# Graph layer with eleven split blocks in group 0 and its first 16 tiles in a new order

## Chip, cores, metric

The kernel runs on one core of one Trainium2 chip. Its time is device time in microseconds (us) of one execution. Engines are named by what the profile calls them: TensorE (PE), VectorE (DVE), ScalarE (ACT), GpSimd (POOL), and SyncE (SP), whose queue issues all loads and stores.

## What is computed

```python
def reference(x, adj):            # x 8192x128, adj 8192x8192, float32
    h = jnp.maximum(_layernorm(x, axis=-1), 0.0)
    msg = jnp.matmul(adj.T, h)
    inv_deg = 1.0 / adj.sum(axis=0)
    inv_deg = jnp.where(jnp.isinf(inv_deg), 0.0, inv_deg)
    return x + msg * inv_deg[:, None]
```

So there is one product of 8192x8192 by 8192x128 with the layer-normed rows, column sums of adj (the degrees), and a division.

## The kernel before

**Tiling.** adj has 64 row tiles of 128 rows. Its 8192 columns are taken in four groups of 2048, each of 16 blocks of 128 columns. A group runs over all 64 tiles: a head of 4 (i is None), then ten chunks of 6 (i = 0 to 9); tile n of the text is the n-th of its group, so tile 16 is the first of chunk i = 2. Each tile is one load of 1 MiB into one of six slots (adj_raw).

**Two ways to multiply a block.** A *split* block is rounded by ScalarE to fp32r (adj_hi, round_adj, L354), VectorE subtracts to get the rest (adj_lo, split_adj, L534), and TensorE multiplies three products, h_hi by adj_hi, h_low by adj_hi, h_hi by adj_lo, in up to three matmuls each (one for each PSUM bank of 512 columns, L729). adj_hi, adj_lo and h_fixed have three slots, free when TensorE has finished the tile (multiplied). A *whole* block is multiplied in fp32 with adj as the weights and h plus a column of ones moving (L705), two matmul instructions a block; the ones give its degree. Group 0 has 10 split and 6 whole blocks, the others 12 and 4.

**Degrees of split blocks.** GpSimd adds the first ones (2 blocks in group 0, 4 in the others; L278, adj_raw into deg_pool, both SBUF) and VectorE the other eight (L552, 1024 columns, the sum in PSUM).

**h in group 0.** x is loaded in parts (x_landed). For chunk i + 1 and i + 2, ScalarE in chunk i sums rows (L323), squares (L331), normalises (L340), rounds h (L346) and copies hi and lo of a tile for TensorE (h_fixed, fix_h, L359). VectorE makes the variance (L518), the negative mean (L513) and the low part of h (chunk_h_lo, L524). GpSimd makes rstd by a power (L285) and the shift (L288), in chunk_scale, which in the loop stands after its addition of tile k = 0. The negative mean of chunk i + 2 overwrites what the shift of chunk i + 1 reads, so it waits for it (shift_ready, L512). In the loop of VectorE (first_iteration) the variance and the negative mean stand between the subtraction and the addition of k = 0 and k = 1. The first four tiles' h is made by VectorE alone (head_relu), chunks 0 and 1 have their statistics from VectorE too.

**Order.** Each engine's program is written by hand and runs in order; semaphores tie them. GpSimd's addition waits in group 0 only for the load (L267), in the other groups also for VectorE's addition of the tile before (L270). TensorE takes a tile's whole blocks first, then hi, then lo, and starts with 22 warm-up products (L801). At the end of a group the sums are copied, the degrees turned, and VectorE divides (inverse, finish_block), in groups 1 to 3 between the steps of the next group's first tiles; for the last group all of it stands at the end.

## Time and profile before

| | us |
|---|---|
| median of 3 runs (lowest, highest) | 795.32 (795.28, 795.84) |
| the profiled execution | 795.22 |
| its span, first to last instruction | 793.4 |
| TensorE busy | 784.8 |
| VectorE busy | 771.7 |
| GpSimd busy | 575.0 |
| ScalarE busy | 524.8 |

The busy times come from the page of the profiled execution, which also shows the granted TensorE clock at its full level in all 40 slices and 277 MB moved at 349 GB/s. A busy share says how full an engine is over the span; which engine sets the pace in a stretch is read from the timelines. Starts are counted from the span's start. Neighbouring instructions of one engine overlap a little in the records, so what an instruction costs in a row of them is the distance to the next one's start.

### The profile page before, as it was taken

What the parts mean: (1) busy time and instruction counts of PE and PEld (TensorE: products, weight loads), DVE (VectorE), ACT (ScalarE), POOL (GpSimd) and SP (SyncE); (2) the same over time, 40 slices, a digit from 0 to 9 for tenths busy, and PEclk for the clock granted to TensorE, in tenths of its full rate; (3) what the DMA queues carried; (4) which work ended last, traced back from release to release, by engine and by line L of the source; (5) the groups of instructions that cost most, each with busy time, mean ns of one, the idle gap of its engine ahead of it and who ended that gap; (6) DMA issues with size and microseconds to landing.
All of it is one profiled execution on the core that took longest, in us unless ns stands there. A gap on an engine that the chain in (4) does not pass through costs nothing.

```text
span 793.4 us, 14954 instructions
## 1 busy us (share of the span) xinstructions
PE 784.8 (99%) x4744; PEld 693.0 (87%) x4744; DVE 771.7 (97%) x684; ACT 524.8 (66%) x859; POOL 575.0 (72%) x284
## 2 busy tenths in 40 slices
PE   8899999999999999999999999999999999999997
PEld 8899999999988888888888888888888888888886
DVE  7899999999999999999999999999999999999997
ACT  4898888886765655665576556556667665665562
POOL 4443544443276889999959669999996768999993
PEclk9999999999999999999999999999999999999999
DMA  9999999999999999999999999999999999999991
GB/s 344 404 402 379 373 360 341 345 340 339 344 331 353 339 376 365 363 365 359 356 344 339 342 329 407 358 348 365 349 377 337 341 344 349 397 366 361 352 340 53
DMA packets 51806, 277.23 MB, mean 349 GB/s; under 512 B 4352, under 2 KB 18432, under 8 KB 19008
## 3 DMA queue, kind: packets, MB, share of 16 engines
q1 hardware_dynamic: 51776, 276.84, 95.5%
q8 instruction: 17, 0.28, 0.1%
q14 instruction: 13, 0.11, 0.0%
HBM read 272.63 MB, written 4.19 MB: 349 GB/s over the span
## 4 chain that ended last, share of the span: by engine, by line
PE 89%; DVE 3%; DMA 3%; issue 2%; ACT 1%; SPq 0%; ACTq 0%; DVEq 0%
PE sums L729 59%; PE sums L705 29%; DMA adj_raw<-in_adj_dram 3%; DVE sums L552 2%; DVE adj_lo L534 1%; DVE x_sb L576 1%; PE sums L760 1%; ACT adj_hi L354 0%; PE sums L775 0%; ACT h_all L331 0%; ACT h_all L340 0%; SPq L205 0%; ACT h_fixed L359 0%; SPq L219 0%; ACT h_all L323 0%
## 5 line engine op out<-in xcount | busy, mean ns | idle before, releaser
L278 POOL TENSOR_TENSOR deg_pool<-deg_pool,adj_raw 128x512 f32<-128x512 f32 (+1 forms) x252 | 542.0, 2151 | 148.5 <-DMA adj_raw<-in_adj_dram 60.1
L354 ACT ACTIVATE adj_hi<-adj_raw 128x1536 fp32r<-128x1536 f32 (+1 forms) x256 | 366.8, 1433 | 251.1 <-PE sums L729 232.5
L534 DVE TENSOR_TENSOR adj_lo<-adj_raw,adj_hi 128x1536 fp32r<-128x1536 f32 (+1 forms) x256 | 444.1, 1735 | 10.4 <-ACT adj_hi L354 8.1
L729 PE MATMUL sums<-adj_hi,h_fixed 128*128 128x512 f32 (+1 forms) x1536 | 411.4, 401 | 0.7 <-ACT h_fixed L359 0.6
L705 PEld LDWEIGHTS sums<-h_all,adj_raw 128*128 128x128 f32 x2304 | 292.0, 191 | 20.6 <-issue 1.7
L729 PEld LDWEIGHTS sums<-adj_hi,h_fixed 128*128 128x128 f32 x1536 | 265.5, 189 | 43.5 <-ACT h_fixed L359 1.1
L552 DVE TENSOR_TENSOR sums<-adj_raw,sums 128x1024 f32<-128x1024 f32 x248 | 301.9, 1217 | 0.0
L705 PE MATMUL sums<-h_all,adj_raw 128*128 (+1 forms) x2304 | 298.4, 275 | 1.9 <-ACT adj_hi L354 1.9
L729 PE MATMUL sums<-adj_lo,h_fixed 128*128 128x512 f32 (+1 forms) x768 | 211.6, 382 | 0.1
L729 PEld LDWEIGHTS sums<-adj_lo,h_fixed 128*128 128x128 f32 x768 | 139.9, 188 | 29.2 <-DVE adj_lo L534 0.6
L359 ACT ACTIVATE h_fixed<-h_all 128x256 fp32r (+1 forms) x256 | 101.9, 402 | 0.8 <-DVE h_all L524 0.8
L285 POOL TENSOR_TENSOR rstd<-var_eps,minus_half 128x6 f32<-128x6 f32 x10 | 15.8, 1583 | 44.3 <-DVE var_eps L518 41.6
L340 ACT ACTIVATE h_all<-x_sb,shift,rstd (+1 forms) x60 | 24.1, 480 | 0.0
L331 ACT ACTIVATE h_all<-x_sb,neg_mean (+1 forms) x48 | 18.5, 387 | 0.0
L323 ACT ACTIVATE h_all<-x_sb (+1 forms) x48 | 14.1, 295 | 0.0
L576 DVE SCALAR_TENSOR_TENSOR x_sb<-sums,inv_used,x_sb 128x128 f32<-128x128 f32 x50 | 13.8, 339 | 0.0
L524 DVE TENSOR_TENSOR h_all<-h_all,h_rounded 128x768 f32 (+2 forms) x11 | 10.8, 977 | 1.8 <-ACT h_rounded L346 1.8
L275 POOL COPY deg_pool<-adj_raw 128x512 f32<-128x512 f32 (+1 forms) x4 | 5.6, 1397 | 8.6 <-DVE deg_dve L549 7.8
L384 ACT ACTIVATE split_sums<-sums 128x512 f32<-128x512 f32 (+1 forms) x12 | 6.3, 580 | 7.9 <-PE sums L729 7.9
L775 PE MATMUL sums<-identity,split_sums 128*128 128x128 f32 x46 | 11.1, 274 | 0.3 <-ACT split_sums L384 0.3
L396 ACT ACTIVATE deg_seen<-sums 128x128 f32<-128x128 f32 x34 | 8.9, 277 | 3.3 <-PE sums L760 3.3
L288 POOL TENSOR_TENSOR shift<-neg_mean,rstd 128x6 f32<-128x6 f32 x10 | 10.2, 1024 | 0.8
(43 smaller groups left out, 120.1 us busy)
## 6 DMA issues: line engine op xcount, KB each, us to landing
adj_raw<-in_adj_dram SPq DMA_DIRECT2D x256, 1024.0 KB, 5.9
out_dram<-x_sb SPq DMA_DIRECT2D x3, 1024.0 KB, 8.6
x_sb<-in_x_dram SPq DMA_DIRECT2D x3, 768.0 KB, 12.1
...
x_sb<-in_x_dram SPq DMA_DIRECT2D x1, 0.5 KB, 9.4
```

Source lines behind the costliest of these rows:

```text
L278: nc.gpsimd.tensor_tensor(part, part, adj_cols, ALU.add).then_inc(pool_added, 1)
L285: nc.gpsimd.tensor_tensor(rstd[:, :], var_eps[:, :], minus_half[:, :], ALU.pow).then_inc(rstd_ready, 1)
L323: last = nc.scalar.activation(h_all[:, t0 + k, 0:D], x_sb[:, t0 + k, :], ACT.Copy, accum_out=row_sum[:, k:k + 1])
L331: last = nc.scalar.activation(h_all[:, t0 + k, 0:D], x_sb[:, t0 + k, :], ACT.Square, bias=neg_mean[:, k:k + 1], accum_out=square_sum[:, k: ...
L340: last = nc.scalar.activation(h_all[:, t0 + k, 0:D], x_sb[:, t0 + k, :], ACT.Relu, bias=shift[:, k:k + 1], scale=rstd[:, k:k + 1])
L354: nc.scalar.activation(adj_hi[:, s, 0:split_cols(g)], adj_raw[:, slot(g, i, k, RAW), 0:split_cols(g)], ACT.Copy).then_inc(hi_ready, 1)
L359: nc.scalar.activation(h_fixed[:, slot(g, i, k, RING), :, :], h_parts[:, tile_of(i, k), :, 0:D], ACT.Copy).then_inc(fixed_ready, 1)
L534: nc.vector.tensor_tensor(adj_lo[:, s, 0:cols], adj_raw[:, raw, 0:cols], adj_hi[:, s, 0:cols].bitcast(F32), ALU.subtract).then_inc(lo_read ...
L552: nc.vector.tensor_tensor(part, adj_cols, part, ALU.add).then_inc(deg_added, 1)
L576: return nc.vector.scalar_tensor_tensor(out=x_sb[:, rows, :], in0=total, scalar=inv_used[:, b:b + 1], in1=x_sb[:, rows, :], op0=ALU.mult, ...
L705: mm = nc.tensor.matmul(sums[:, WHOLE_BANK0 + j // PER_BANK[g], w:w + SUM_W], adj_raw[:, raw, c:c + P], h_all[:, t, 0:SUM_W], start=first ...
L729: mm = nc.tensor.matmul(sums[:, SPLIT_BANK0 + b, 0:w], weights, moving[:, s, c:c + w], start=first and p == 0, stop=last and p == 2, skip_ ...
```

## The change

Group 0 gets 11 split and 5 whole blocks. GpSimd adds 3 blocks there instead of 2, so VectorE still adds 8. The whole blocks are spread over two PSUM banks as 3 and 2, and so finish_whole and copy_whole run once for each bank, in every group.

The first 16 tiles (head, i = 0 and i = 1) are written out anew for every engine. The head's h is made in two halves; the first half's rounding goes straight into h_fixed. TensorE there takes the whole blocks as soon as a tile has landed, before it is rounded, and the warm-up is 14 products. x is loaded in smaller parts. VectorE's additions are put behind later subtractions. In this stretch (and in i = 9) GpSimd's addition waits for the subtraction of its tile.

In the loop, i = 2 to 8, GpSimd's addition waits for the load and for VectorE's addition of the tile before, at k = 5 also for the low part of h. VectorE's variance and negative mean now stand in front of the subtraction of k = 0 and k = 1. chunk_scale is unchanged and still follows GpSimd's addition of k = 0; the negative mean still waits for shift_ready.

The diff, cut to its core (iteration_1 of ScalarE is like iteration_0; the head helpers only split loops in two):

```diff
-    SPLIT = (10, 12, 12, 12)
+    SPLIT = (11, 12, 12, 12)
...
-    PER_BANK = tuple(w // WHOLE_BANKS for w in WHOLE)
+    PER_BANK = tuple((-(-w // 2), w // 2) for w in WHOLE)
...
-    POOL_BLOCKS = (2, 4, 4, 4)
+    POOL_BLOCKS = (3, 4, 4, 4)
...
-    x_parts = [0, HEAD, HEAD + RAW, HEAD + 3 * RAW, HEAD + 5 * RAW, HEAD + 7 * RAW, TILES]
-    stretches = [(1, 3), (3, 5), (5, ITERS - 2)]
+    HALF = HEAD // 2
+    x_parts = [0, HEAD] + [HEAD + RAW * n for n in (1, 2, 3, 5, 7, ITERS)]
+    stretches = [(2, 3), (3, 5), (5, ITERS - 2)]
...
+        def wait_fixed(eng, g, i, k):
+            if g == 0 and i is None and k < HALF:
+                eng.wait_ge(head_lo_ready, 1)
+            else:
+                eng.wait_ge(fixed_ready, unit(g, i, k) + 1 - HALF)
+        def whole_bank_sums(g, b):
...
-            reload(0, None, 1, 3)
+            reload(0, None, 1, HEAD)
             load_x(2)
-            reload(0, None, 3, HEAD)
-            reload(0, 0, 0, RAW // 2)
+            reload(0, 0, 0, 2)
             load_x(3)
-            reload(0, 0, RAW // 2, RAW)
+            reload(0, 0, 2, RAW)
+            load_x(4)
             reload(0, 1, 0, RAW)
             for n, (i0, i1) in enumerate(x_stretches):
...
-                pool.wait_ge(adj_landed[slot(g, i, k, RAW)], 16 * uses(g, i, k))
-                if g > 0:
+                if g == 0 and (i is None or isinstance(i, int)):
+                    pool.wait_ge(lo_ready, unit(g, i, k) + 1)
+                else:
+                    pool.wait_ge(adj_landed[slot(g, i, k, RAW)], 16 * uses(g, i, k))
                     wait_back(pool, deg_added, g, i, k, 1)
+                    if g == 0 and k == RAW - 1:
+                        wait_chunk(pool, h_ready, i + 1)
...
-            pool.wait_ge(head_var_ready, 1)
-            nc.gpsimd.tensor_tensor(rstd[:, 0:HEAD], var_eps[:, 0:HEAD], minus_half[:, 0:HEAD],
-                                    ALU.pow).then_inc(head_step, 1)
-            for k in range(HEAD):
+            for n in range(2):
+                half = slice(n * HALF, (n + 1) * HALF)
+                pool.wait_ge(head_var_ready, n + 1)
+                nc.gpsimd.tensor_tensor(rstd[:, half], var_eps[:, half], minus_half[:, half],
+                                        ALU.pow).then_inc(head_rstd_ready, 1)
+            add_degrees(0, None, 0)
+            chunk_scale(0)
+            for k in range(1, HEAD):
                 add_degrees(0, None, k)
-                if k == 2:
-                    chunk_scale(0)
-            with pool.Fori(0, ITERS - 1) as i:
+                if k == HEAD - 1:
+                    chunk_scale(1)
+            for k in range(RAW):
+                add_degrees(0, 0, k)
+            for k in range(RAW):
+                add_degrees(0, 1, k)
+                if k == 0:
+                    chunk_scale(2)
+            with pool.Fori(2, ITERS - 1) as i:
...
-                nc.scalar.activation(whole_sums[:, :, 0:PER_BANK[g] * SUM_W], whole_bank_sums(g),
-                                     ACT.Copy).then_inc(whole_copied, 1)
+                for b in range(WHOLE_BANKS):
+                    nc.scalar.activation(whole_sums[:, b, 0:PER_BANK[g][b] * SUM_W], whole_bank_sums(g, b),
+                                         ACT.Copy).then_inc(whole_copied, 1)
...
+            def iteration_0():
+                for k in range(RAW):
+                    round_adj(0, 0, k)
+                    if k == 0:
+                        wait_chunk(act, h_ready, 0)
+                    fix_h(0, 0, k)
+                    if k == 1:
+                        act.wait_ge(x_landed[3], 16)
+                        sum_rows(2, 0, RAW // 2)
+                    if k == 2:
+                        wait_scale(act, shift_ready, 1)
+                        normalise(1, 0, RAW // 2)
+                    if k == 3:
+                        normalise(1, RAW // 2, RAW)
+                    if k == 4:
+                        wait_chunk(act, relu_ready, 1)
+                        round_h(1)
+                        sum_rows(2, RAW // 2, RAW)
+                    if k == 5:
+                        wait_scale(act, mean_ready, 0)
+                        sum_squares(2, 0, RAW)
...
+            act.wait_ge(head_relu_ready, 1)
+            nc.scalar.activation(h_fixed[:, 0:HALF, 0, :], h_all[:, 0:HALF, 0:D],
+                                 ACT.Copy).then_inc(head_hi_ready, 1)
             round_adj(0, None, 0)
             act.wait_ge(relu_ready, 1)
-            round_h(None)
+            nc.scalar.activation(h_rounded[:, 0:HALF, :], h_all[:, HALF:HEAD, 0:D],
+                                 ACT.Copy).then_inc(rounded_ready, 1)
+            round_adj(0, None, 1)
             wait_chunk(act, h_ready, None)
-            fix_h(0, None, 0)
-            for k in range(1, HEAD):
-                round_and_fix(0, None, k)
+            round_and_fix(0, None, 2)
             act.wait_ge(shift_ready, 1)
-            normalise(0)
+            normalise(0, 0, RAW // 2)
+            round_and_fix(0, None, 3)
+            normalise(0, RAW // 2, RAW)
             act.wait_ge(relu_ready, 2)
             round_h(0)
-            act.wait_ge(x_landed[2], 16)
-            first_iteration(0, True, True)
+            iteration_0()
+            iteration_1()
...
+            def second_half_lo():
+                dve.wait_ge(rounded_ready, 1)
+                nc.vector.tensor_tensor(h_all[:, HALF:HEAD, SUM_W:SUM_W + D], h_all[:, HALF:HEAD, 0:D],
+                                        h_rounded[:, 0:HALF, :].bitcast(F32),
+                                        ALU.subtract).then_inc(h_ready, 1)
...
+                b0 = SPLIT[g]
+                for bank in range(WHOLE_BANKS):
+                    blocks = PER_BANK[g][bank]
+                    whole = bank_sums(bank).rearrange("p (j w) -> p j w", w=SUM_W)
+                    def reciprocals(to):
+                        step(nc.vector.reciprocal(to, whole[:, :, D]))
+                    inverse(reciprocals, b0, blocks)
+                    for j in range(blocks):
+                        last = finish_block(g, b0 + j, whole[:, j, 0:D])
+                    b0 += blocks
...
-                    split_adj(0, i, k)
-                    if next_h and k == 0 and not (isinstance(i, int) and i == 0):
+                    if next_h and k == 0:
                         variance(i + 1)
                     if later_h and k == 1:
                         negative_mean(i + 2)
+                    split_adj(0, i, k)
                     add_degrees(0, i, k)
...
+            dve.wait_ge(x_landed[0], 16)
+            head_moments(0)
+            head_variance(0)
+            head_subtract(0)
+            head_moments(1)
+            head_relu(0, head_relu_ready)
+            head_variance(1)
+            head_subtract(1)
+            dve.wait_ge(head_hi_ready, 1)
+            head_lo(h_fixed[:, 0:HALF, 1, :], h_fixed[:, 0:HALF, 0, :]).then_inc(head_lo_ready, 1)
+            head_lo(h_all[:, 0:HALF, SUM_W:SUM_W + D], h_fixed[:, 0:HALF, 0, :])
+            head_relu(1, relu_ready)
             split_adj(0, None, 0)
-            add_degrees(0, None, 0)
             dve.wait_ge(x_landed[1], 16)
             chunk_stats(0)
-            split_adj(0, None, 1)
             dve.wait_ge(stats_ready, 1)
             chunk_moments()
+            head_scale(0)
+            split_adj(0, None, 1)
+            add_degrees(0, None, 0)
+            second_half_lo()
+            split_adj(0, None, 2)
             add_degrees(0, None, 1)
-            head_scale(0)
-            split_adj(0, None, 2)
-            add_degrees(0, None, 2)
+            split_adj(0, None, 3)
             dve.wait_ge(x_landed[2], 16)
             chunk_stats(1)
-            split_adj(0, None, 3)
+            chunk_h_lo(0)
+            split_adj(0, 0, 0)
             dve.wait_ge(stats_ready, 2)
             chunk_moments()
+            head_scale(1)
+            add_degrees(0, None, 2)
+            split_adj(0, 0, 1)
             add_degrees(0, None, 3)
-            chunk_h_lo(0)
-            head_scale(1)
-            first_iteration(0, True, True)
-            with dve.Fori(1, ITERS - 2) as i:
+            split_adj(0, 0, 2)
+            add_degrees(0, 0, 0)
+            split_adj(0, 0, 3)
+            add_degrees(0, 0, 1)
+            split_adj(0, 0, 4)
+            add_degrees(0, 0, 2)
+            negative_mean(2)
+            split_adj(0, 0, 5)
+            chunk_h_lo(1)
+            add_degrees(0, 0, 3)
+            add_degrees(0, 0, 4)
+            variance(2)
+            split_adj(0, 1, 0)
+            add_degrees(0, 0, 5)
+            negative_mean(3)
+            split_adj(0, 1, 1)
+            add_degrees(0, 1, 0)
+            add_degrees(0, 1, 1)
+            for k in range(2, RAW):
+                split_adj(0, 1, k)
+                add_degrees(0, 1, k)
+                if k == 4:
+                    chunk_h_lo(2)
+            with dve.Fori(2, ITERS - 2) as i:
...
-            WARM_UP = 22
+            WARM_UP = 14
...
+                if g == 0 and (i is None or isinstance(i, int) and i < 2):
+                    pe.wait_ge(adj_landed[slot(g, i, k, RAW)], 16 * uses(g, i, k))
+                    multiply_whole(g, i, k, first, last)
+                    pe.wait_ge(hi_ready, unit(g, i, k) + 1)
+                else:
+                    pe.wait_ge(hi_ready, unit(g, i, k) + 1)
+                    multiply_whole(g, i, k, first, last)
+                wait_fixed(pe, g, i, k)
                 multiply_split(g, i, k, first, last, between).then_inc(multiplied, 1)
```

## Rows read from the trace of the kernel before

**Rows 1.** The page: busy time, and the chain that ended last, by engine.

```profile
PE 784.8 (99%) x4744; PEld 693.0 (87%) x4744; DVE 771.7 (97%) x684; ACT 524.8 (66%) x859; POOL 575.0 (72%) x284
...
PE 89%; DVE 3%; DMA 3%; issue 2%; ACT 1%; SPq 0%; ACTq 0%; DVEq 0%
```

**Rows 2.** Timeline of TensorE, group 0: start us, us recorded, engine, line, instructions.

```profile
9.50 1.50 PE L705 MATMUL sums<-h_all,adj_raw 128*128 128x129 f32 x12
...
161.39 1.50 PE L705 MATMUL sums<-h_all,adj_raw 128*128 x12
...
210.69 0.28 PE L729 MATMUL sums<-adj_lo,h_fixed 128*128 128x256 f32 x1
210.81 1.05 PE L705 MATMUL sums<-h_all,adj_raw 128*128 128x129 f32 x8
```

**Rows 3.** Timeline of TensorE, one tile in group 1 and the next tile's first.

```profile
302.16 1.05 PE L705 MATMUL sums<-h_all,adj_raw 128*128 x8
...
304.42 0.84 PE L729 MATMUL sums<-adj_lo,h_fixed 128*128 128x512 f32 x3
305.10 0.61 PE L705 MATMUL sums<-h_all,adj_raw 128*128 x4
```

**Rows 4.** Timeline of VectorE, group 0, parts of two chunks.

```profile
129.55 0.95 DVE L524 TENSOR_TENSOR h_all<-h_all,h_rounded 128x768 f32 x1
130.42 1.48 DVE L534 TENSOR_TENSOR adj_lo<-adj_raw,adj_hi 128x1280 fp32r<-128x1280 f32 x1
131.82 1.22 DVE L552 TENSOR_TENSOR sums<-adj_raw,sums 128x1024 f32<-128x1024 f32 x1
...
134.35 0.16 DVE L518 TENSOR_SCALAR var_eps<-square_sum 128x6 f32<-128x6 f32 x1
...
135.56 1.48 DVE L534 TENSOR_TENSOR adj_lo<-adj_raw,adj_hi 128x1280 fp32r<-128x1280 f32 x1
137.12 0.68 DVE L513 TENSOR_SCALAR neg_mean<-row_sum 128x6 f32<-128x6 f32 x1
```

**Rows 5.** Timeline of GpSimd beside it.

```profile
134.59 1.33 POOL L285 TENSOR_TENSOR rstd<-var_eps,minus_half 128x6 f32<-128x6 f32 x1 [4.97 <-DVE var_eps L518]
136.00 1.09 POOL L288 TENSOR_TENSOR shift<-neg_mean,rstd 128x6 f32<-128x6 f32 x1
137.05 2.36 POOL L278 TENSOR_TENSOR deg_pool<-deg_pool,adj_raw 128x256 f32<-128x256 f32 x3
```

**Rows 6.** Timelines of VectorE and, last, of GpSimd in group 1.

```profile
301.26 1.74 DVE L534 TENSOR_TENSOR adj_lo<-adj_raw,adj_hi 128x1536 fp32r<-128x1536 f32 x1
302.93 1.22 DVE L552 TENSOR_TENSOR sums<-adj_raw,sums 128x1024 f32<-128x1024 f32 x1
304.06 1.74 DVE L534 TENSOR_TENSOR adj_lo<-adj_raw,adj_hi 128x1536 fp32r<-128x1536 f32 x1
...
301.51 2.67 POOL L278 TENSOR_TENSOR deg_pool<-deg_pool,adj_raw 128x512 f32<-128x512 f32 x1
```

**Rows 7.** Timelines of GpSimd and VectorE where group 1 begins.

```profile
209.45 1.30 POOL L278 TENSOR_TENSOR deg_pool<-deg_pool,adj_raw 128x512 f32<-128x512 f32 x1 [2.96 <-DVE sums L544]
...
209.50 2.86 DVE L534 TENSOR_TENSOR adj_lo<-adj_raw,adj_hi 128x1536 fp32r<-128x1536 f32 x1 [0.19 <-ACT adj_hi L354]
```

**Rows 8.** Timeline of ScalarE: the rounding of tile 1.

```profile
10.43 1.27 ACT L354 ACTIVATE adj_hi<-adj_raw 128x1280 fp32r<-128x1280 f32 x1 [0.78 <-DMA adj_raw<-in_adj_dram]
```

**Rows 9.** TensorE's warm-up up to 7 us (ns min/median/max); GpSimd's addition of tile 10.

```profile
L802 PE MATMUL sums<-identity x25: 421/421/580, 1.6 to 6.9; 128*128 128x128 f32 x25
...
39.27 0.74 POOL L278 TENSOR_TENSOR deg_pool<-deg_pool,adj_raw 128x256 f32<-128x256 f32 x1 [1.75 <-DMA adj_raw<-in_adj_dram]
```

**Rows 10.** Timeline of GpSimd: a shift with nothing in its way.

```profile
18.64 0.20 POOL L288 TENSOR_TENSOR shift<-neg_mean,rstd 128x6 f32<-128x6 f32 x1
```

**Rows 11.** Timeline of VectorE at the end.

```profile
785.41 0.18 DVE L584 RECIPROCAL inv_deg<-sums 128x4 f32<-128x4 f32 x1
...
786.42 4.31 DVE L576 SCALAR_TENSOR_TENSOR x_sb<-sums,inv_used,x_sb 128x128 f32<-128x128 f32 x16
```

More of the change, by code:

```diff
@@ L50, in build_gnn_kernel @@
     assert all(-(-s // PER_ROUND) == ROUNDS for s in SPLIT) and SPLIT_BANK0 + ROUNDS == WHOLE_BANK0
-    assert all(n * WHOLE_BANKS == w and n * SUM_W <= BANK for n, w in zip(PER_BANK, WHOLE))
+    assert all(n[0] * SUM_W <= BANK for n in PER_BANK)
     assert all((s - n) * P <= 2 * BANK for s, n in zip(SPLIT, POOL_BLOCKS))
@@ L483, in head_relu, with head_subtract @@
+            def head_subtract(n):
+                for k in half(n):
+                    last = nc.vector.tensor_scalar(h_all[:, k, 0:D], x_sb[:, k, :], moments[:, k, 0:1],
+                                                   None, ALU.subtract)
+                last.then_inc(head_subtracted, 1)
+            def head_relu(n, ready):
+                dve.wait_ge(head_subtracted, n + 1)
+                dve.wait_ge(head_rstd_ready, n + 1)
+                for k in half(n):
                     last = nc.vector.tensor_scalar(h_all[:, k, 0:D], h_all[:, k, 0:D],
@@ L580, in finish_whole @@
             def finish_whole(g, bank_sums):
-                whole = bank_sums.rearrange("p b (j w) -> p b j w", w=SUM_W)
-                def reciprocals(to):
-                    step(nc.vector.reciprocal(to, whole[:, :, :, D]))
-                inverse(reciprocals, SPLIT[g], WHOLE_BANKS, PER_BANK[g])
-                for j in range(WHOLE[g]):
-                    last = finish_block(g, SPLIT[g] + j, whole[:, j // PER_BANK[g], j % PER_BANK[g], 0:D])
+                b0 = SPLIT[g]
[8 more added lines that the diff above has]
+                    b0 += blocks
                 last.then_inc(whole_finished, 1)
@@ L685, in _ @@
             dve.wait_ge(whole_final, GROUPS)
[L686 removed]
+            finish_whole(g, lambda b: whole_bank_sums(g, b))
             for r in range(ROUNDS):
@@ L807, in _ @@
                              between=finish_between(g - 1, k) if g > 0 else nothing)
[L808 to L813 removed]
+                i0 = 2 if g == 0 else 3
+                for i in range(i0):
+                    for k in range(RAW):
+                        multiply(g, i, k, between=(finish_between(g - 1, HEAD + RAW * i + k) if g > 0
+                                                   else nothing))
                 with pe.Fori(i0, ITERS - 1) as i:
```

121 lines of the change are left out of this document (70 added, 51 removed).

## Prediction

> **What bounds the kernel now.** I read the page first: TensorE is busy 99% of the span and its two product lines carry nearly the whole chain that ended last, but VectorE is busy 97% too [rows 1]. So a change can lose on VectorE what it wins on TensorE, and the two have to be counted per tile. Next the timeline of TensorE. Tile 48 begins at 161.39 and group 1 at 210.81 [rows 2]: 3.09 us for each of 16 tiles in group 0, with no stall, and counted back at that pace tile 18 begins at 68.7. In groups 1 to 3 a tile takes 2.94 us (302.16 to 305.10) [rows 3]. Tile 0 begins at 9.50 [rows 2]; 64 tiles of 3.09 would end at 207.3, and group 0 ends 3.5 later: that is what TensorE waits, and since the later tiles run without a stall, it waits among the first. Then VectorE: in group 0 a subtraction of 1280 columns is followed by the next instruction after 1.40 us (130.42 to 131.82) [rows 4], an addition of 1024 after 1.13 (302.93 to 304.06) [rows 6]. GpSimd's rows beside it show the third fact: GpSimd and VectorE hold each other up [rows 5].
>
> **How they hold each other up.** In groups 1 to 3 GpSimd's addition of 512 columns starts 0.25 us behind VectorE's subtraction, is recorded for 2.67 us, and ends 1.25 us after VectorE's own addition (which reads PSUM) has begun; the subtraction keeps its 1.74 [rows 6]. With VectorE out of its way it takes 1.30 [rows 7]. So whoever comes second waits for the whole of the other's instruction, except beside VectorE's addition. The other way round, a subtraction that starts behind a 1.30 us GpSimd addition took 2.86 instead of 1.74 [rows 6, 7]. The negative mean, 128x6 elements, takes 0.68 where the variance of the same size takes 0.16: it starts 0.07 behind a GpSimd addition and ends with it [rows 4, 5].
>
> The Trainium skill, SBUF — State Buffer, section "Who interferes with whom", says that a VectorE instruction with two SBUF inputs and a GpSimd instruction that reads SBUF block each other fully, in order of issue, and one with a single SBUF input does not. The rows agree for additions (2.86 for 1.74 behind GpSimd). They do not for rstd: a subtraction that starts at 135.56, while rstd is recorded to 135.92, keeps its 1.48 [rows 4, 5]. By the rule, rival (a) below would pay up to 1.33 us more in each chunk and be no rival; by the row it pays nothing. The forecast's sum is the same by both.
>
> **The change, part by part.**
>
> *Eleven split blocks.* One fp32 whole block is two matmuls; twelve are recorded over 1.50 us [rows 2] of which the last has 0.28, so a start every 0.11, and 0.22 us goes. Instead three 256-column matmuls become 384 wide. A 512-column matmul takes 0.23 (three in 0.68, 304.42 to 305.10) [rows 3] and a 256-column one 0.12 (210.69 to 210.81) [rows 2]; the 384 is not in the trace, and halfway between is 0.175, so 3 x 0.055 = 0.165 comes. Bounds: 0.12 (the third matmul costs what it cost) and 0.23, which are 2.87 and 3.20 us a tile; where VectorE sets the pace neither shows. I take halfway: 3.09 - 0.22 + 0.165 = 3.03; halfway between the two groups' periods is 3.02. I take 3.02. Over 64 tiles this is worth 4.4 us, if TensorE is fed.
>
> *VectorE and ScalarE per six tiles.* The subtraction grows to 1408 columns: halfway between 1.40 and 1.67 (301.26 to 302.93 [rows 6]) is 1.535. Its addition stays at 1024 columns, 1.13. Six of each are 15.99; the low part of h adds 0.87 (129.55 to 130.42) [rows 4] and the variance, recorded for 0.16, about 0.07 in the flow: 16.93 us against TensorE's 6 x 3.02 = 18.12. Slack 1.2. ScalarE's rounding of 1280 columns takes 1.27 [rows 8], 1.40 in proportion; ScalarE was busy 66% of the span [rows 1] and the addition is 0.8 us in 18, so this stays covered.
>
> *The tie and the negative mean in the loop (tiles 16 to 51).* Here I see the cost. GpSimd's addition of a tile now waits for VectorE's addition of the tile before. VectorE's next subtraction starts 0.09 before that addition ends (304.06, end 304.15), GpSimd only after it ended (301.51 against a subtraction at 301.26) [rows 6], so the subtraction goes first and GpSimd's addition runs beside VectorE's addition. For 384 columns it takes 1.0, halfway between 0.74 for 256 and 1.30 for 512 [rows 7, 9]. For tile 0 of a chunk call the start of VectorE's addition s: GpSimd's addition ends at s + 0.97. Only then does GpSimd compute rstd, 1.33 and 0.08 more to the shift (134.59 to 136.00), and the shift, 0.2 alone [rows 5, 10], so shift is there at s + 2.58. The negative mean now stands in front of the subtraction of tile 1 and waits for this shift; queued behind it are that subtraction, the additions and all later steps of VectorE, and TensorE waits for the subtraction. Before, all of this ran beside the subtraction of tile 1. And as now, GpSimd goes on at once with its next addition, 0.07 ahead of the negative mean [rows 4, 5], which then ends with it at s + 3.55; the subtraction starts at s + 3.47 instead of s + 1.13. That is 2.34 us more, 1.19 us of it covered by the slack: a chunk takes 16.93 + 2.34 = 19.27 us. Before it took 6 x 3.09 = 18.5. Bounds: 18.12 (GpSimd never in the way) and 20.3 (one more addition of 1.0 in front of a subtraction). The six chunks of this kind are those of tiles 16 to 51; in the last two there is no negative mean, and TensorE runs at 3.02.
>
> *The first 16 tiles.* TensorE's warm-up matmuls start 0.22 apart while they take 421 ns (25 from 1.6 to 6.9 us) [rows 9] and then 0.11 like those of group 0; 28 instead of 44 end near 7.6 instead of 9.5. TensorE so starts 1.9 us earlier, but tile 1 lands at 10.43 [rows 8] and the lead is spent there. DMA: in front of tile 10 the same bytes are loaded in either kernel (ten tiles of adj and 34 of x), so tile 10, landed at 39.27 [rows 9], lands there again; counting back from tile 48, TensorE reached it at about 43.8, 4.5 later, so the loads are not the limit beyond it. The limit is VectorE. The correction of h's second half is there near 15.1 (tile 1's hi at 11.8, its subtraction, addition and 0.4 us); ScalarE waits for it before it rounds tile 2, so the subtraction of tile 2 starts at 16.5. From there to the end of that of tile 17: 16 subtractions 24.6, 16 additions 18.1, statistics, moments and scale of chunk 1 1.9, three low parts 2.6, small steps 0.3, a wait of 1.5 for shift 2 in front of the negative mean of chunk 3 (the same wait as in the loop, without GpSimd's next addition, which is tied to a later subtraction), the loop's 2.34 once, 1.0 for one subtraction behind a GpSimd addition that has fallen back by a tile, 0.2 for ScalarE: 52.5, so 69.0. TensorE then needs 0.6: tile 18 starts at 69.6, 0.9 later than now. The same sum puts tile 16 at 62.1, where it begins at about 62.5 now. Bounds for tile 18: 67.4 (TensorE reaches 16 by 61.4 and is fed) and 71.
>
> *finish_whole by bank.* Four dependent small steps come a second time. In groups 1 to 3 they lie beside slack (a VectorE tile is 2.80, TensorE's 2.94), 0.8 us against about 1.1 that the next subtraction has: nothing. At the end nothing covers them: VectorE runs from 786.42 to its end without a pause, 16 steps in 4.31, and the chain ends there; the inverse before it takes from 785.41 to 786.42 [rows 11]. So +0.9, between 0.8 (steps of 0.2) and 1.0.
>
> **Sum.** Tile 18 at 69.6; five chunks of 19.27 bring tile 48 to 166.0 (161.39 now); 16 tiles at 3.02 end group 0 at 214.3, 3.5 later than 210.81. With the 0.9 of the end, +4.4. The profiled execution took 795.22 (span 793.4), so 799.6; the median of the three timed is 795.32, 0.1 above it, and I say 799.5 for either.
>
> **Rivals.** (a) *TensorE stays the bound, faster.* If VectorE is ahead and waits for ScalarE at tile 0 of a chunk, GpSimd's addition gets in first, costs 1.0, and rstd and shift run beside the subtraction; a chunk is then about 18.0, under 18.12. Tile 18 at 68.2, 46 tiles at 3.02: group 0 ends at 207.1, -3.7 + 0.9 gives 792.4. For it: VectorE is idle 3% of the span now [rows 1], so it does get ahead at times; against it: the start leaves VectorE no lead. It decides from the point at which VectorE is more than one rounding ahead. (b) *The negative mean gets in front of GpSimd's next addition*: a chunk is 19.27 - 0.77 = 18.5, as before; tile 48 at 161.4, group 0 ends 1.1 earlier, 795.0. Against it: GpSimd was first by 0.07. (c) *The start is as quick as the loads allow*: tile 10 at 39.3, then 3.02: 202.4, and 787.7. Against it is VectorE's sum. (d) *More collisions*: GpSimd's longer addition also reaches a subtraction once per chunk, 20.3 a chunk: five more us, 804.6.
>
> **Chances.** Forecast 0.52, (a) 0.21, (b) 0.15, (c) 0.05, (d) 0.07. The forecast's own range is 797.0 to 801.8, from 0.3 a chunk and 1.4 at the start. The range of 8 in 10 leaves out (c), (d) and a little of (a): 791.5 to 802.0. A measurement can tell about 0.2%, 1.6 us, from no change. Faster: (a), (c) and a part of (b), 0.29; within 0.2%: most of (b) and the forecast's low end, 0.15; slower 0.56.
>
> **What would show it.** Right: the negative mean in the loop takes about 1.0 us and VectorE is idle some 1.4 us in front of it, waiting for GpSimd's shift; TensorE waits about 1.15 us once in six tiles for a low part from VectorE, tiles otherwise 3.02 apart; tile 18 near 69.6; the end 0.9 longer. Wrong: a negative mean of 0.16 without a wait, tiles 3.02 apart all through the loop, tile 18 before 67.4, a 384-column matmul at 0.23.

## The result, and the profile after

The changed kernel takes 802.45 us (median of four, 802.06 to 804.07) against 795.52 before: a ratio of 1.0091, 95% interval 1.0077 to 1.0105. It is slower, as forecast, but by 6.9 us where 4.2 were given, and 0.45 us beyond the upper end of the range, 802.0.

The page after, as in [rows 1] busy time by engine and the chain that ended last by engine and line:

```profile
PE 784.1 (98%) x4602; PEld 686.2 (86%) x4602; DVE 775.9 (97%) x703; ACT 531.8 (66%) x863; POOL 624.6 (78%) x285
...
PE 50%; DVE 25%; issue 17%; POOL 3%; ACT 2%; DMA 1%; DVEq 0%; SPq 0%; POOLq 0%; ACTq 0%
PE sums L872 35%; PE sums L849 15%; DVE sums L657 13%; DVE adj_lo L639 7%; POOL deg_pool L299 2%; DVE x_sb L681 2%; DMA adj_raw<-in_adj_dram 1%; POOL rstd L306 1%; ACT adj_hi L386 1%; DVE inv_clamped L672 1%; DVE inv_finite L674 1%; ACT split_sums L417 0%; DVE inv_used L676 0%; DVE deg_sums L825 0%; ACT whole_sums L404 0%
```

TensorE's part of the chain has gone from 89% to 50%. VectorE has 25%, its addition and subtraction (L657, L639) above all, and "issue" 17%. GpSimd's addition and rstd (L299, L306) are new on it. The kernel is no longer one that TensorE alone sets the pace of.

In this profiled execution (804.07 us) tile 0 is there late. ScalarE's timeline, its first rounding of an adjacency tile:

```profile
8.31 1.38 ACT L386 ACTIVATE adj_hi<-adj_raw 128x1408 fp32r<-128x1408 f32 x1 [1.86 <-DMA adj_raw<-in_adj_dram]
```

The same row of another execution of the same kernel, the run c0_changed below (800.5 us of span):

```profile
6.55 1.38 ACT L386 ACTIVATE adj_hi<-adj_raw 128x1408 fp32r<-128x1408 f32 x1 [0.31 <-DMA adj_raw<-in_adj_dram]
```

There tile 0 is rounded at 6.55, and everything up to group 1 lies some 1.8 us earlier. So the late 8.31 is not a part of the change, and I read the changed kernel from c0_changed. Where the time went, from the starts of tiles in TensorE's timeline (each tile's first fp32 matmul; tiles of a group are numbered from 0 to 63):

| us | before | changed | difference | predicted difference |
|---|---|---|---|---|
| tile 18 of group 0 starts | 68.75 | 69.84 | +1.1 | +0.9 |
| from there to tile 48 | 92.64 | 96.20 | +3.6 | +3.7 |
| to the end of group 0 | 49.42 | 48.49 | -0.9 | -1.1 |
| group 1 | 191.62 | 192.91 | +1.3 | 0 |
| group 2 | 191.68 | 192.74 | +1.1 | 0 |
| group 3 up to its tile 62 | 185.85 | 186.55 | +0.7 | 0 |
| from there to the end of the span | 13.47 | 13.77 | +0.3 | +0.9 |
| span | 793.4 | 800.5 | +7.1 | +4.4 |

Tile 62 of group 3 is the last but one (the expectation of e4 below calls it the last). The late execution (804.07) has +1.4, +0.8 and +0.7 in groups 1 to 3, so 0.3 us in one of these rows can be a difference between two executions of one kernel.

The loop of group 0, answering to [rows 4]: VectorE from one variance to the next.

```profile
120.11 0.16 DVE L617 TENSOR_SCALAR var_eps<-square_sum 128x6 f32<-128x6 f32 x1
120.19 1.61 DVE L639 TENSOR_TENSOR adj_lo<-adj_raw,adj_hi 128x1408 fp32r<-128x1408 f32 x1
121.72 1.22 DVE L657 TENSOR_TENSOR sums<-adj_raw,sums 128x1024 f32<-128x1024 f32 x1
124.28 0.96 DVE L612 TENSOR_SCALAR neg_mean<-row_sum 128x6 f32<-128x6 f32 x1 [1.34 <-POOL shift L309]
125.15 1.61 DVE L639 TENSOR_TENSOR adj_lo<-adj_raw,adj_hi 128x1408 fp32r<-128x1408 f32 x1
126.69 1.22 DVE L657 TENSOR_TENSOR sums<-adj_raw,sums 128x1024 f32<-128x1024 f32 x1
...
139.35 0.16 DVE L617 TENSOR_SCALAR var_eps<-square_sum 128x6 f32<-128x6 f32 x1
```

GpSimd beside it, answering to [rows 5]:

```profile
120.28 2.40 POOL L299 TENSOR_TENSOR deg_pool<-deg_pool,adj_raw 128x384 f32<-128x384 f32 x1 [0.34 <-DVE sums L657]
122.64 1.32 POOL L306 TENSOR_TENSOR rstd<-var_eps,minus_half 128x6 f32<-128x6 f32 x1
124.05 0.20 POOL L309 TENSOR_TENSOR shift<-neg_mean,rstd 128x6 f32<-128x6 f32 x1
124.20 1.00 POOL L299 TENSOR_TENSOR deg_pool<-deg_pool,adj_raw 128x384 f32<-128x384 f32 x1
127.98 2.33 POOL L299 TENSOR_TENSOR deg_pool<-deg_pool,adj_raw 128x384 f32<-128x384 f32 x1 [2.77 <-DVE sums L657]
```

And TensorE, tiles 1 and 2 of the chunk, answering to [rows 2]:

```profile
123.45 1.28 PE L849 MATMUL sums<-h_all,adj_raw 128*128 x10
124.49 1.52 PE L872 MATMUL sums<-adj_hi,h_fixed 128*128 128x512 f32 x6
126.82 0.91 PE L872 MATMUL sums<-adj_lo,h_fixed 128*128 128x512 f32 x3 [0.81 <-DVE adj_lo L639]
127.56 1.28 PE L849 MATMUL sums<-h_all,adj_raw 128*128 x10
...
130.60 1.28 PE L849 MATMUL sums<-h_all,adj_raw 128*128 x10
```

Read together: GpSimd's addition (120.28, recorded for 2.40 where 1.00 is enough) waits behind the subtraction of tile 0 and ends at 122.68; rstd and shift follow; VectorE stands idle for 1.34 us until the shift is there; GpSimd's next addition starts at 124.20, 0.08 ahead of the negative mean, which then takes 0.96 instead of 0.16. TensorE's lo matmuls of that tile wait for the subtraction, and the tile takes 4.11 us where the next takes 3.04. From variance to variance the chunk is 139.35 - 120.11 = 19.24 us; 19.27 was predicted.

### The profile page after: what moved, and what is told of

The parts are those of the page before. It is cut to its first block, busy times and chain, and to the rows that moved or that the text cites. A ratio compares the mean times of both kernels' runs of the same rounds, so it can differ in the third digit from the quotient of the medians.

```text
span 802.2 us, 14690 instructions
## 1 busy us (share of the span) xinstructions
PE 784.1 (98%) x4602; PEld 686.2 (86%) x4602; DVE 775.9 (97%) x703; ACT 531.8 (66%) x863; POOL 624.6 (78%) x285
## 4 chain that ended last, share of the span: by engine, by line
PE 50%; DVE 25%; issue 17%; POOL 3%; ACT 2%; DMA 1%; DVEq 0%; SPq 0%; POOLq 0%; ACTq 0%
PE sums L872 35%; PE sums L849 15%; DVE sums L657 13%; DVE adj_lo L639 7%; POOL deg_pool L299 2%; DVE x_sb L681 2%; DMA adj_raw<-in_adj_dram 1%; POOL rstd L306 1%; ACT adj_hi L386 1%; DVE inv_clamped L672 1%; DVE inv_finite L674 1%; ACT split_sums L417 0%; DVE inv_used L676 0%; DVE deg_sums L825 0%; ACT whole_sums L404 0%
## 5 line engine op out<-in xcount | busy, mean ns | idle before, releaser
L299 POOL TENSOR_TENSOR deg_pool<-deg_pool,adj_raw 128x512 f32<-128x512 f32 (+1 forms) x252 | 599.4, 2378 | 150.2 <-DVE sums L657 83.6
L386 ACT ACTIVATE adj_hi<-adj_raw 128x1536 fp32r<-128x1536 f32 (+1 forms) x256 | 373.7, 1460 | 247.3 <-PE sums L872 222.9
L639 DVE TENSOR_TENSOR adj_lo<-adj_raw,adj_hi 128x1536 fp32r<-128x1536 f32 (+1 forms) x256 | 444.7, 1737 | 7.7 <-ACT adj_hi L386 5.6
L872 PE MATMUL sums<-adj_hi,h_fixed 128*128 128x512 f32 (+1 forms) x1536 | 419.0, 406 | 1.6 <-ACT h_fixed L391 1.5
L872 PEld LDWEIGHTS sums<-adj_hi,h_fixed 128*128 128x128 f32 x1536 | 269.1, 189 | 45.5 <-ACT adj_hi L386 1.8
L657 DVE TENSOR_TENSOR sums<-adj_raw,sums 128x1024 f32<-128x1024 f32 x248 | 302.3, 1219 | 0.1
L849 PEld LDWEIGHTS sums<-h_all,adj_raw 128*128 128x128 f32 x2176 | 281.0, 191 | 19.1 <-issue 1.0
L849 PE MATMUL sums<-h_all,adj_raw 128*128 (+1 forms) x2176 | 284.0, 274 | 0.8 <-DMA adj_raw<-in_adj_dram 0.8
L872 PE MATMUL sums<-adj_lo,h_fixed 128*128 128x512 f32 (+1 forms) x768 | 216.8, 389 | 9.4 <-DVE adj_lo L639 9.1
L371 ACT ACTIVATE h_all<-x_sb,shift,rstd 128x128 f32<-128x128 f32 (+1 forms) x60 | 24.4, 480 | 0.5 <-POOL shift L309 0.5
L306 POOL TENSOR_TENSOR rstd<-var_eps,minus_half 128x6 f32<-128x6 f32 x10 | 13.3, 1329 | 4.8 <-DVE var_eps L605 4.8
L612 DVE TENSOR_SCALAR neg_mean<-row_sum 128x6 f32<-128x6 f32 x8 | 7.0, 876 | 9.7 <-POOL shift L309 9.7
L623 DVE TENSOR_TENSOR h_all<-h_all,h_rounded 128x768 f32 (+1 forms) x10 | 9.5, 946 | 0.0
## 6 DMA issues: line engine op xcount, KB each, us to landing
x_sb<-in_x_dram SPq DMA_DIRECT2D x3, 384.0 KB, 13.5
```

What stands on the lines that cost most here:

```text
L299: nc.gpsimd.tensor_tensor(part, part, adj_cols, ALU.add).then_inc(pool_added, 1)
L306: nc.gpsimd.tensor_tensor(rstd[:, :], var_eps[:, :], minus_half[:, :], ALU.pow).then_inc(rstd_ready, 1)
L371: last = nc.scalar.activation(h_all[:, t0 + k, 0:D], x_sb[:, t0 + k, :], ACT.Relu, bias=shift[:, k:k + 1], scale=rstd[:, k:k + 1])
L386: nc.scalar.activation(adj_hi[:, s, 0:split_cols(g)], adj_raw[:, slot(g, i, k, RAW), 0:split_cols(g)], ACT.Copy).then_inc(hi_ready, 1)
L639: nc.vector.tensor_tensor(adj_lo[:, s, 0:cols], adj_raw[:, raw, 0:cols], adj_hi[:, s, 0:cols].bitcast(F32), ALU.subtract).then_inc(lo_read ...
L657: nc.vector.tensor_tensor(part, adj_cols, part, ALU.add).then_inc(deg_added, 1)
```

## The experiments

The differences below are against the changed kernel, 802.45, unless said otherwise. The table at the end of this section has the stretches of all runs.

### c0_changed: once more

> The changed kernel once more, for a second profile. In the profiled run on record (804.07) tile 0 landed at 8.31 us, in the kernel before at 6.68. If that is a part of the change, it is there again; if it belongs to that one execution, tile 0 lands near 6.7, tile 18 starts near 70 instead of 71.66 and the run takes about 802.3. The six chunks of the loop take 19.25 us each in either case.

Measured: 802.45 us, tile 0 at 6.55 us, tile 18 at 69.84, tile 48 at 166.04; the five chunks take 96.20, 19.24 each. The late first tile was the other execution's. Group 0 ends at 214.53 (214.3 predicted).

### e1_mean_behind: the negative mean back behind the subtraction

```diff
-                    if later_h and k == 1:
-                        negative_mean(i + 2)
                     split_adj(0, i, k)
+                    if later_h and k == 1:
+                        negative_mean(i + 2)
                     add_degrees(0, i, k)
```

> Only the negative mean of the loop goes back behind the subtraction of tile 1 in a chunk. Theory (VectorE waits for the shift and then for GpSimd's addition): the shift is now made beside the subtraction, only the second wait of about 1.0 us stays, a chunk is 16.93 + 1.2 = 18.1 us for VectorE, TensorE's 18.15 sets the pace, and six chunks give back 1.1 each: 795.8. Rival (the longer subtraction and the tie of GpSimd fill VectorE whatever stands where): 801 to 802.5.

Measured: 794.93 us, 7.5 less; 0.9992 of the kernel before (0.9981 to 1.0003). VectorE's and GpSimd's timelines:

```profile
136.39 0.16 DVE L617 TENSOR_SCALAR var_eps<-square_sum 128x6 f32<-128x6 f32 x1
136.46 1.61 DVE L639 TENSOR_TENSOR adj_lo<-adj_raw,adj_hi 128x1408 fp32r<-128x1408 f32 x1
138.00 1.22 DVE L657 TENSOR_TENSOR sums<-adj_raw,sums 128x1024 f32<-128x1024 f32 x1
139.13 1.61 DVE L639 TENSOR_TENSOR adj_lo<-adj_raw,adj_hi 128x1408 fp32r<-128x1408 f32 x1
140.83 0.97 DVE L612 TENSOR_SCALAR neg_mean<-row_sum 128x6 f32<-128x6 f32 x1
141.71 1.22 DVE L657 TENSOR_TENSOR sums<-adj_raw,sums 128x1024 f32<-128x1024 f32 x1
...
138.91 1.33 POOL L306 TENSOR_TENSOR rstd<-var_eps,minus_half 128x6 f32<-128x6 f32 x1
140.76 1.01 POOL L299 TENSOR_TENSOR deg_pool<-deg_pool,adj_raw 128x384 f32<-128x384 f32 x1
```

The negative mean still ends with GpSimd's addition (0.97), but the 1.34 idle is gone: rstd runs beside the subtraction of tile 1. The thirty tiles from 18 to 48 take 90.81 us, 3.03 each, with no wait of TensorE left. Of the 7.5 us, 5.4 are in these thirty tiles and 1.45 in tiles 16 and 17, the first of the loop. The rival is out: one instruction's place is worth the whole loss in the loop and more.

### e2_scale_first: GpSimd's rstd and shift before its addition

```diff
                 for k in range(RAW):
-                    add_degrees(0, i, k)
                     if k == 0:
                         chunk_scale(i + 1)
+                    add_degrees(0, i, k)
```

> Only GpSimd's order in the loop changes: rstd and shift of the next chunk come before its addition of tile 0, not behind it. The negative mean stays in front of the subtraction. Theory: the shift is there by the time VectorE reaches the negative mean, which then waits 0.2 us at most; VectorE needs about 17.3 us a chunk, TensorE 18.15: 795.7, like the other edit though nothing of VectorE's order is undone. Rival (the place of the negative mean itself costs): 801 to 802.5.

Measured: 796.68 us, 5.8 less, 1 us short of what I expected. The negative mean stands where the change put it, so its place as such is not what costs. The rest is in the timelines of GpSimd and VectorE:

```profile
135.72 2.64 POOL L306 TENSOR_TENSOR rstd<-var_eps,minus_half 128x6 f32<-128x6 f32 x1 [0.41 <-DVE var_eps L617]
138.44 0.20 POOL L309 TENSOR_TENSOR shift<-neg_mean,rstd 128x6 f32<-128x6 f32 x1
138.68 3.38 POOL L299 TENSOR_TENSOR deg_pool<-deg_pool,adj_raw 128x384 f32<-128x384 f32 x2
...
135.55 1.61 DVE L639 TENSOR_TENSOR adj_lo<-adj_raw,adj_hi 128x1408 fp32r<-128x1408 f32 x1
137.09 1.22 DVE L657 TENSOR_TENSOR sums<-adj_raw,sums 128x1024 f32<-128x1024 f32 x1
138.67 0.17 DVE L612 TENSOR_SCALAR neg_mean<-row_sum 128x6 f32<-128x6 f32 x1 [0.36 <-POOL shift L309]
138.85 2.33 DVE L639 TENSOR_TENSOR adj_lo<-adj_raw,adj_hi 128x1408 fp32r<-128x1408 f32 x1
```

rstd starts 0.17 behind the subtraction and is recorded for 2.64 us, 1.3 more than alone: it too waits for the subtraction. The shift so comes 0.36 late, and GpSimd's addition, now behind it, holds up the next subtraction (2.33 instead of 1.61). My 17.3 us a chunk were 18.3. The trace of the kernel before already had such an rstd, 0.03 behind a subtraction, which the expectation did not use:

```profile
24.11 2.65 POOL L285 TENSOR_TENSOR rstd<-var_eps,minus_half 128x6 f32<-128x6 f32 x1 [1.56 <-DVE var_eps L506]
...
24.08 1.49 DVE L534 TENSOR_TENSOR adj_lo<-adj_raw,adj_hi 128x1280 fp32r<-128x1280 f32 x1
```

### e3_addition_after_mean: only the second wait taken away

```diff
                 for k in range(RAW):
+                    if k == 1:
+                        pool.wait_ge(mean_ready, i + 1)
                     add_degrees(0, i, k)
```

(and GpSimd's loop cut so that chunk 8, which makes no negative mean, has none of it)

> Only GpSimd's addition of tile 1 in the loop waits until the negative mean is made. It takes away the 0.97 us that the negative mean spends behind it and leaves the wait of 1.35 for the shift. Theory with both waits in the sum: a chunk is 19.25 - 0.85 = 18.4, six chunks give 5.1 back: 797.2. If only the wait for the shift counts: 802.3.

Measured: 798.41 us, 4.0 less where some 5.1 were expected. VectorE's timeline:

```profile
140.81 0.17 DVE L619 TENSOR_SCALAR neg_mean<-row_sum 128x6 f32<-128x6 f32 x1 [1.34 <-POOL shift L309]
```

The negative mean takes 0.17; the wait of 1.34 in front of it stays. A chunk is 92.83 / 5 = 18.57 us (18.4 expected). So of the 1.1 us by which a chunk of the changed kernel is longer than TensorE's 18.16, the second wait is 0.7 and the first, what is then left, 0.4; the two overlap with one slack and don't add up.

### e4_one_chain: one chain of small steps for a group's whole blocks

(what is left out takes the reciprocal, the clamp, the comparison and the product once over both banks)

```diff
                 b0 = SPLIT[g]
+                if g > 0:
...
                 for bank in range(WHOLE_BANKS):
```

> The changed kernel, but for groups 1 to 3 the whole blocks are again divided in one chain over both banks; group 0's stay at two chains. The prediction took the second chain for hidden in groups 1 to 3 and 0.9 us at the end. Measured, group 2 (divides group 1's blocks) took 0.77 us longer than before, group 3 0.70, the end 0.4. Theory (the 0.8 us make VectorE late, and it is still late when the last rounds are divided, 16 to 20 tiles on): groups 2 and 3 take 191.7 and 185.9 us up to their last tile as before, group 1 stays at 192.9, the end gives 0.4 back: 802.4 - 1.9 = 800.5. Rival (something else in these groups, the copies by bank or loads): 802.4 or 802.0.

Measured: 800.01 us, 2.4 less. Group 2 is at 191.73 and group 3 at 185.90, as before the change; group 1, whose blocks still have two chains, at 192.93; the end at 13.2. Where TensorE loses it in c0_changed, tile 22 of group 2 (TensorE, then VectorE):

```profile
476.31 1.62 PE L872 MATMUL sums<-adj_hi,h_fixed 128*128 128x512 f32 x6
478.44 0.98 PE L872 MATMUL sums<-adj_lo,h_fixed 128*128 128x512 f32 x3 [0.50 <-DVE adj_lo L639]
...
475.24 1.11 DVE L681 SCALAR_TENSOR_TENSOR x_sb<-sums,inv_used,x_sb 128x128 f32<-128x128 f32 x4
476.28 2.10 DVE L639 TENSOR_TENSOR adj_lo<-adj_raw,adj_hi 128x1536 fp32r<-128x1536 f32 x1
```

The lo matmuls wait 0.50 for a subtraction that starts behind four finish steps and takes 2.10 instead of 1.75. The same place in e4_one_chain:

```profile
475.87 1.62 PE L890 MATMUL sums<-adj_hi,h_fixed 128*128 128x512 f32 x6
477.32 0.84 PE L890 MATMUL sums<-adj_lo,h_fixed 128*128 128x512 f32 x3
...
474.80 2.10 DVE L639 TENSOR_TENSOR adj_lo<-adj_raw,adj_hi 128x1536 fp32r<-128x1536 f32 x1
```

The subtraction takes 2.10 there too, but starts 1.07 us ahead of TensorE's hi matmuls instead of 0.03, and nothing waits. So the 0.8 us of the second chain, spent at tile 2, are not made up by tile 22. The copies by bank (copy_whole) are still in e4, so in groups 2 and 3 they cost nothing.

### e5_ten_blocks and e6_old_order_eleven: the two halves of the change

e5 is the changed kernel with

```diff
-    SPLIT = (11, 12, 12, 12)
+    SPLIT = (10, 12, 12, 12)
-    POOL_BLOCKS = (3, 4, 4, 4)
+    POOL_BLOCKS = (2, 4, 4, 4)
```

> The changed kernel with ten split blocks and two of GpSimd in group 0, all of its new order kept. Theory: VectorE's chunk in the loop is 6 x 2.53 + 0.94 + 1.85 = 18.0 us, below TensorE's 18.5, so no stall in the loop; tile 18 starts near 66.9 (68.75 before), then 3.09 a tile: group 0 ends at 209.0 instead of 210.81, and the chains by bank cost their 2.8 us later: 796.5. Rival (the new order alone, not the eleventh block, makes VectorE the bound): a stall of about 1 us in each chunk stays, 801 or more.

e6 is the kernel before with these lines the other way round, and what eleven blocks need (banks of 3 and 2, copy_whole and finish_whole by bank).

> The kernel before with eleven split blocks, three of GpSimd, banks of 3 and 2 and the chains by bank, and nothing of the new order. VectorE now has 0.7 us to spare in a chunk of 18.5 and gets 0.81 for the longer subtractions, 0.27 for the negative mean behind a longer GpSimd addition and 0.3 for collisions: about 19.1 against TensorE's 18.15, in all chunks of the loop. Theory: group 0 ends near 215, the later groups cost 2.8 more: 802.5, so the old order has no room for the eleventh block either. Rival (collisions vanish where VectorE is never idle): a chunk of 18.3, group 0 at 209, 796.5.

Measured: e5 796.14 us (1.0011 of before, 1.0000 to 1.0021), e6 806.26 (1.0132, 1.0115 to 1.0149). In e5 the thirty tiles take 92.64, to the hundredth what they take before the change: TensorE sets the pace, and its loss is the later groups'. In e6 they take 96.35, 19.3 a chunk. Its VectorE and GpSimd:

```profile
110.11 2.38 DVE L535 TENSOR_TENSOR adj_lo<-adj_raw,adj_hi 128x1408 fp32r<-128x1408 f32 x1
113.55 2.38 DVE L535 TENSOR_TENSOR adj_lo<-adj_raw,adj_hi 128x1408 fp32r<-128x1408 f32 x1
...
129.65 2.39 DVE L535 TENSOR_TENSOR adj_lo<-adj_raw,adj_hi 128x1408 fp32r<-128x1408 f32 x1
...
110.01 4.44 POOL L278 TENSOR_TENSOR deg_pool<-deg_pool,adj_raw 128x384 f32<-128x384 f32 x3
124.89 8.01 POOL L278 TENSOR_TENSOR deg_pool<-deg_pool,adj_raw 128x384 f32<-128x384 f32 x5
```

GpSimd's additions, tied only to the loads, come in runs, and two subtractions in six take 2.38 instead of 1.61 (the third line above is the first of the next six). With the 0.9 us of a negative mean that takes 0.97, that is 16.93 + 1.5 + 0.9 = 19.3. The size was missed, 806.26 against 802.5: two chunks after the loop stall as well (tiles 48 to 64 take 52.3 us), which I had not counted. So the eleventh block costs in either order: 10.7 us in the old one (against 795.52), 6.3 in the new one (against e5). The two are not alike: e5 has the chains by bank too, the kernel before has not, so the 10.7 hold their cost as well. In tiles 18 to 64 alone the eleventh block costs 6.6 us in the old order and 2.6 in the new one.

### e8_mended, e9_mended_ten, e10_mended_untied

e8 is the changed kernel with e1's edit and

```diff
+                    n0 = PER_BANK[g][0]
+                    steps[0] += 1
+                    nc.vector.reciprocal(to[:, 0:n0], whole(0)[:, :, D]).then_inc(inv_step, 1)
+                    step(nc.vector.reciprocal(to[:, n0:], whole(1)[:, :, D]))
+                inverse(reciprocals, b0, WHOLE[g])
...
-            negative_mean(3)
             split_adj(0, 1, 1)
             add_degrees(0, 1, 0)
+            negative_mean(3)
```

> The changed kernel with three places mended: the negative mean of the loop behind the subtraction (795.0 alone); in every group two reciprocals and then one chain of three steps instead of two chains, so that the second bank costs 0.2 us instead of 0.8 (groups 1 to 3 and the end give 0.5 to 0.7 each back, some 2.2 in all); and the negative mean of chunk 3 behind the subtraction of tile 11 and the addition of tile 10, where the shift it waits for is there, so that VectorE's wait of 1.6 us in the first 16 tiles goes and tile 16 starts near 60.8 instead of 62.3. Sum: 795.0 - 2.2 - 1.5 = 791.3, 0.5% under the kernel before. Rival (the stalls move to VectorE's other steps): 793 to 795.

Measured: 791.73 us, 0.9951 of the kernel before (0.9935 to 0.9968), the fastest of all. Groups 1 to 3 are at 191.86, 191.68 and 185.90, the end at 13.1. In the first 16 tiles the gain was smaller than expected, tile 16 at 61.5: the negative mean there still waits 0.43 for the shift, and ends with GpSimd's addition.

e9 is e8 with ten split blocks; e10 is e8 with

```diff
                     pool.wait_ge(adj_landed[slot(g, i, k, RAW)], 16 * uses(g, i, k))
-                    wait_back(pool, deg_added, g, i, k, 1)
-                    if g == 0 and k == RAW - 1:
-                        wait_chunk(pool, h_ready, i + 1)
+                    if g > 0:
+                        wait_back(pool, deg_added, g, i, k, 1)
```

so it takes away both ties of group 0's loop, the one to VectorE's addition and the one at k = 5 to the low part of h.

> The mended kernel (791.7) with ten split blocks and two of GpSimd in group 0. TensorE sets the pace in both, 3.09 us a tile here and 3.03 there, 0.055 to 0.06 for each of some 50 tiles beyond the start, 2.9 us; the first 16 tiles, where VectorE is short, need up to 1 us less with the shorter subtractions. Theory: 791.7 + 2.9 - 1.0 = 793.6. Rival (the eleventh block gives nothing even when TensorE sets the pace): 791.5.

> The mended kernel (791.7) with GpSimd's addition in group 0's loop tied only to the load again, as in the kernel before. Theory (the tie keeps GpSimd's additions beside VectorE's; without it they reach into subtractions of 1.61 us and make them 2.38, as in the old order with eleven blocks, where a chunk took 19.35): up to 1.2 us a chunk over TensorE's 18.16 in six chunks, 797 to 799. Rival (the tie is of no use once the negative mean stands behind the subtraction): 791.7.

Measured: e9 793.28 us (0.9975 of before, 0.9965 to 0.9984), e10 800.16 (797 to 799 expected). The eleventh block is worth about 1.5 us once nothing else is in its way; the two intervals against the kernel before just meet (up to 0.9968, from 0.9965), so that this gain is there rests on the stretches below more than on the medians. Without the ties the time is back at 800: two subtractions in six take 2.4 again, 19.36 us a chunk. VectorE's timeline of e10:

```profile
110.09 2.39 DVE L637 TENSOR_TENSOR adj_lo<-adj_raw,adj_hi 128x1408 fp32r<-128x1408 f32 x1
113.53 2.38 DVE L637 TENSOR_TENSOR adj_lo<-adj_raw,adj_hi 128x1408 fp32r<-128x1408 f32 x1
...
129.64 2.40 DVE L637 TENSOR_TENSOR adj_lo<-adj_raw,adj_hi 128x1408 fp32r<-128x1408 f32 x1
```

Stretches of all runs, in us, from TensorE's timelines (start of tile 18; tiles 18 to 48; 48 to 64; groups 1, 2 and 3, the last up to its tile 62; from there to the end):

| run | median | 18 | 18-48 | 48-64 | 1 | 2 | 3 | end |
|---|---|---|---|---|---|---|---|---|
| before | 795.52 | 68.75 | 92.64 | 49.42 | 191.62 | 191.68 | 185.85 | 13.5 |
| c0_changed | 802.45 | 69.84 | 96.20 | 48.49 | 192.91 | 192.74 | 186.55 | 13.8 |
| e1_mean_behind | 794.93 | 70.45 | 90.81 | 48.44 | 192.63 | 192.41 | 186.38 | 13.7 |
| e2_scale_first | 796.68 | 68.81 | 91.46 | 48.49 | 193.15 | 192.47 | 186.60 | 13.7 |
| e3_addition_after_mean | 798.41 | 69.15 | 92.83 | 48.83 | 192.98 | 192.42 | 186.85 | 13.7 |
| e4_one_chain | 800.01 | 69.60 | 96.18 | 48.49 | 192.93 | 191.73 | 185.90 | 13.2 |
| e5_ten_blocks | 796.14 | 68.14 | 92.64 | 49.42 | 192.58 | 192.44 | 186.59 | 13.8 |
| e6_old_order_eleven | 806.26 | 69.09 | 96.35 | 52.28 | 193.76 | 192.43 | 186.56 | 14.0 |
| e8_mended | 791.73 | 67.59 | 90.81 | 48.44 | 191.86 | 191.68 | 185.90 | 13.1 |
| e9_mended_ten | 793.28 | 67.64 | 92.64 | 49.42 | 191.65 | 191.77 | 185.90 | 13.1 |
| e10_mended_untied | 800.16 | 68.64 | 96.80 | 50.16 | 192.55 | 191.82 | 185.85 | 13.1 |

The column of tile 18 holds what the first load took in each profiled execution: in those of e1, e5 and e9 ScalarE rounds tile 0 at 8.2 to 8.6 us, in that of e10 at 7.45, in all others at 6.4 to 6.7. So it is read within about 2 us.

## Why the prediction was right, and where it was wrong

**Eleven split blocks.** Predicted 3.02 us a tile; 3.03 where TensorE is fed. Halfway between the neighbours was right for the 384-column matmul. What it is worth is there only with VectorE out of the way: 1.8 us in tiles 18 to 48 and 1.0 in tiles 48 to 64, e8 against e9. The medians show 1.5 of it: up to tile 18 ten blocks are ahead (tile 18 is level in the two traces though e9's tile 0 is rounded 1.8 us later, 8.17 against 6.35), and group 1 gives 0.2 back. In e9 tile 16 even starts 1.3 us before that of e8 (60.19 against 61.53); most of this is lost again at once, in a wait of 1.0 for ScalarE's h_fixed.

**VectorE per chunk, the tie and the negative mean.** Right in mechanism and size. The wait for the shift was 1.34 (1.4 predicted), the negative mean 0.96 (1.0), the chunk 19.24 (19.27), TensorE waits once in six tiles, 1.1 us. e1, e2 and e3 each take away another link of this chain and each gives time back; e1's alone gives 7.5. Rivals (a), (b) and (d) did not happen: VectorE had no lead, GpSimd was first again, by 0.08, and no subtraction of the chunk takes more than 1.61. In (a) rstd was to run beside the subtraction at no cost; e2 shows that it does not where the subtraction starts first. The negative mean has a single SBUF input and is held all the same (0.96 instead of 0.16). The prediction's sentence on such instructions (the Trainium skill, SBUF — State Buffer, section "Who interferes with whom") left out that they are free of GpSimd only outside the modes that use both ports; which mode the negative mean runs in no trace shows.

**The first 16 tiles.** Tile 16 at 62.33 (62.1 predicted), tile 18 at 69.84 (69.6), TensorE's tile 0 started at 7.23 (the warm-up was to end at 7.6). From the subtraction of tile 2 (16.25, 16.5 predicted) to the end of that of tile 17 (69.04, 69.0 predicted) VectorE stands still only for the two shifts, 1.62 and 1.34, as the sum had it. TensorE waits for it at tiles 10 to 12 and 17 and runs at its own 3.02 in between. One term of the sum did not come: no subtraction met a GpSimd addition (1.0 us). In its place the negative mean of chunk 2 took 1.02 (at 36.62) instead of 0.16, which I had not counted; that the two are nearly equal is luck. The rival (c), a start as quick as the loads allow, did not happen.

**finish_whole by bank: the step that failed.** I put it at nothing in groups 1 to 3, because the next subtraction has about 1.1 us to spare and 0.8 fits. It measured 1.3, 1.1 and 0.7 us, 3.1 in all, more than the miss of 2.95. The comparison was made at one tile, the next one. But in these groups VectorE gains only 0.14 us on TensorE with a plain tile (2.94 against 2.80), and between tile 2 and tile 22 it has more to do: the split blocks' inverse and twelve (in group 1 eleven) finish steps. Nearly all of the slack was spent on those already (in group 3 the changed kernel loses 0.7 of the chain's 0.8 us), and the loss comes out as waits at tiles 18 and 22. In group 1 a part is lost at the next tile already: tile 3 takes 3.19 us in c0 (2.97 in e1 and e5, 2.94 in e8). e4 shows the cause: with one chain groups 2 and 3 are back to within 0.05 us. For group 1 no run changes the chain alone. Nearest are e8 against e1 (191.86 against 192.63) and e9 against e5 (191.65 against 192.58), where the second chain is most of what differs there: 0.8 to 0.9 of the 1.3. The rest is the 0.3 from e1 to c0 and perhaps 0.2 for the eleventh block (e8 against e9), no more than two executions can differ, and stays open.

**The end.** Predicted +0.9, measured +0.3. The new chains take 0.81 us each, where the one before took 1.01 with a pause of 0.2 behind its reciprocal, and the steps after it run as fast; VectorE's part grew by 0.5 (792.18 to 798.01 against 785.41 to 790.73), and from its end to the end of the span, the last store, it is 0.2 less. So the second chain costs its 0.8, but the first has lost its pause, and the store gives some back. Rows of c0_changed that answer to [rows 11]:

```profile
792.18 0.17 DVE L692 RECIPROCAL inv_deg<-sums 128x2 f32<-128x2 f32 x1
...
792.99 0.61 DVE L681 SCALAR_TENSOR_TENSOR x_sb<-sums,inv_used,x_sb 128x128 f32<-128x128 f32 x2
...
794.30 3.71 DVE L681 SCALAR_TENSOR_TENSOR x_sb<-sums,inv_used,x_sb 128x128 f32<-128x128 f32 x14
```

**The range.** It was set from the loop and the start, whose terms held within 0.3 us; nothing in it stood for the term that I had put at zero. By luck the 0.6 us too much at the end hid a part of the 3.1.
